# Causal masks as half-row products, a transposed maximum split over three engines, and FP4 rounding by the exponent

## What was changed

Three things. First, in the causal stages each 128x128 mask product becomes two products of 64 rows: one half of the identity's rows times one half of the mask's, on rows 0 to 63 for even heads and 64 to 127 for odd heads, and the half whose mask is zero in half its columns is cut to 64 columns. Second, of the four VectorE operations on the transposed maxima, the first (negate and round to bf16) goes to ScalarE, the second (the remainder) stays on VectorE in a step `tail` behind `M1`, and the third and fourth go to GpSimd. Third, FP4 rounding: the comparisons against seven midpoints are replaced by adding and subtracting 1.5 * 2^22 times the value's power of two (at least 1).

```diff
+    both = lambda a: np.tile(a.reshape(2, 64, P).transpose(1, 0, 2), (2, 1, 1))
+    c["ident_half"], c["mask_half"] = both(c["identb"]), both(c["mask_qk"])
+    c["mask_half2"] = both(np.where(row > col, NEG, 0.0).astype(bf))
...
-        STEPS = "M0 E0 turn M1 E1 E2 M2 A E3 V0 M3 E4 B V1 M4 V2 M5 C output".split()
+        STEPS = "M0 E0 turn M1 tail E1 E2 M2 A E3 V0 M3 E4 B V1 M4 V2 M5 C output".split()
...
                 if causal:
-                    for j in range(j0, j0 + k):
-                        at = slot * U + 512 * (j % 2) + w * ((j - j0) // 2) + qt * P
-                        mm = pe.matmul(ps[:, at:at + P], identb[:, :], mqk[:, :], start=False, stop=True,
-                                       skip_group_check=True)
+                    for z in range(2):
+                        for j in range(j0, j0 + k):
+                            at, r = slot * U + 512 * (j % 2) + w * ((j - j0) // 2) + qt * P, 64 * (j % 2)
+                            mm = pe.matmul(ps[:, at + 64 * z:at + P], halves[r:r + 64, z, :], mqk[r:r + 64, z, 64 * z:P],
+                                           start=False, stop=z == 1, skip_group_check=True)
...
                 if causal:
-                    for j, kt, c in eunits[e]:
-                        at = slot * U + c
-                        mm = pe.matmul(ps[:, at:at + P], identb[:, :], mkq[:, :], start=False, stop=True,
-                                       skip_group_check=True)
+                    for z in range(2):
+                        for j, kt, c in eunits[e]:
+                            at, r, w = slot * U + c, 64 * (j % 2), 64 * (z + 1)
+                            mm = pe.matmul(ps[:, at:at + w], halves[r:r + 64, z, :], mkq[r:r + 64, z, 0:w],
+                                           start=False, stop=z == 1, skip_group_check=True)
...
                 if step == "turn":
-                    pe.wait_ge(nm_ready, n + 3)
+                    pe.wait_ge(nm_rest, n + 2)
...
+            # ScalarE
+            def turn(n, p):
+                act.wait_ge(m_ps, n + 1)
+                act.wait_ge(nm_in, 96 * n + 1)
+                nc.scalar.activation(nm[:, p, 0, :], misc[0:HG * T, 0:P], ACT.Copy, scale=-1.0).then_inc(nm_hi, 1)
...
+            # GpSimd
+            def turn(n, p):
+                pool.wait_ge(nm_rest, n + 1)
+                stand_alone(pool, st.tick)
+                nc.gpsimd.tensor_copy(nm[:, p, 1, :], nrest[:, :]).then_inc(nm_mid, 1)
+                pool.wait_ge(nm_mid, n + 1)
+                nc.gpsimd.tensor_tensor(nm[:, p, 2, :], nrest[:, :], nm[:, p, 1, :], ALU.subtract).then_inc(nm_ready, 1)
...
             # VectorE
             def turn(n, p):
-                link, _ = chain(dve, nm_step, 3 * n)
-                dve.wait_ge(m_ps, n + 1)
+                dve.wait_ge(nm_hi, n + 1)
                 dve.wait_ge(nm_ready, n + 1)
-                dve.wait_ge(nm_in, 96 * n + 1)
-                link(nc.vector.tensor_scalar(nm[:, p, 0, :], mT, -1.0, None, ALU.mult))
-                link(nc.vector.scalar_tensor_tensor(out=nrest[:, :], in0=mT, scalar=-1.0, in1=nm[:, p, 0, :],
-                                                    op0=ALU.mult, op1=ALU.subtract))
-                link(nc.vector.tensor_copy(nm[:, p, 1, :], nrest[:, :]))
-                nc.vector.tensor_tensor(nm[:, p, 2, :], nrest[:, :], nm[:, p, 1, :], ALU.subtract).then_inc(nm_ready, 1)
+                nc.vector.scalar_tensor_tensor(out=nrest[:, :], in0=misc[0:HG * T, 0:P], scalar=-1.0, in1=nm[:, p, 0, :],
+                                               op0=ALU.mult, op1=ALU.subtract).then_inc(nm_rest, 1)
...
-                        elif step == "turn":
+                        elif step == "tail":
                             turn(n + 1, (g + 1) % 2)
...
             # fp4_ffn, quantise, on VectorE
             link(nc.vector.reciprocal(rsc[0:r, 0:n], scl[0:r, 0:n]))
+            link(nc.vector.tensor_scalar(rsc[0:r, 0:n], rsc[0:r, 0:n], 1.0 - 2.0 ** -23, None, ALU.mult))
             link(nc.vector.tensor_tensor(V, s3, bc(rsc), ALU.mult))
-            link(nc.vector.tensor_scalar(bits(A), bits(V), 0x7FFFFFFF, None, ALU.bitwise_and))
-            gt = lambda out, m, into: nc.vector.scalar_tensor_tensor(out=out, in0=A, scalar=m, in1=into,
-                                                                     op0=ALU.is_gt, op1=ALU.add)
-            link(nc.vector.tensor_scalar(C0, A, 5.0, 2.0, ALU.is_gt, ALU.mult))
-            link(gt(C0, 3.5, C0))
-            link(gt(C0, 2.5, C0))
-            link(nc.vector.tensor_scalar(C1, A, 1.75, None, ALU.is_gt))
-            link(gt(C1, 1.25, C1))
-            link(gt(C1, 0.75, C1))
-            link(gt(C1, 0.25, C1))
-            link(nc.vector.scalar_tensor_tensor(out=C1, in0=C0, scalar=2.0, in1=C1, op0=ALU.mult, op1=ALU.add))
-            link(nc.vector.scalar_tensor_tensor(out=C1, in0=C1, scalar=0.5, in1=bc(scl), op0=ALU.mult, op1=ALU.mult))
-            link(nc.vector.tensor_scalar(bits(V), bits(V), -0x80000000, None, ALU.bitwise_and))
-            return nc.vector.tensor_tensor(bits(d3), bits(C1), bits(V), ALU.bitwise_or)
+            link(nc.vector.tensor_scalar(bits(A), bits(V), 0x7F800000, None, ALU.bitwise_and))
+            link(nc.vector.tensor_scalar(A, A, 1.0, 1.5 * 2.0 ** 22, ALU.max, ALU.mult))
+            link(nc.vector.tensor_tensor(V, V, A, ALU.add))
+            link(nc.vector.tensor_tensor(V, V, A, ALU.subtract))
+            return nc.vector.tensor_tensor(d3, V, bc(scl), ALU.mult)
```

More of the change, by code:

```diff
@@ L163, in narrow_head_attention @@
     if causal:
-        STEPS = "M0 E0 turn M1 E1 E2 M2 A E3 V0 M3 E4 B V1 M4 V2 M5 C output".split()
+        STEPS = "M0 E0 turn M1 tail E1 E2 M2 A E3 V0 M3 E4 B V1 M4 V2 M5 C output".split()
     else:
-        STEPS = "M0 E0 turn M1 E1 M2 E2 A M3 E3 V0 E4 B M4 E5 V1 C M5 E6 E7 V2 D M6 V3 M7 output".split()
+        STEPS = "M0 E0 turn M1 tail E1 M2 E2 A M3 E3 V0 E4 B M4 E5 V1 C M5 E6 E7 V2 D M6 V3 M7 output".split()
     lastv = [s for s in STEPS if s[0] == "V"][-1]
@@ L185, in narrow_head_attention @@
         wq_s, wk_s, wv_s, wo_s = sb("wq", [P, D]), sb("wk", [P, D]), sb("wv", [P, D]), sb("wo", [P, D])
-        identf, identb = sb("identf", [P, P]), sb("identb", [P, P], BF16)
-        mqk, mkq = sb("mqk", [P, P], BF16), sb("mkq", [P, P], BF16)
+        identf = sb("identf", [P, P])
+        halves, mqk, mkq = (sb(x, [P, 2, P], BF16) for x in ("halves", "mqk", "mkq"))
         headsum = sb("headsum", [P, H] if normed else [P, 1])
@@ L216, in narrow_head_attention @@
         stacked = sem("stacked"); stack_in = sem("stack_in"); s1_ready = sem("s1_ready"); mx_done = sem("mx_done")
-        m_ps = sem("m_ps"); nm_step = sem("nm_step"); nm_ready = sem("nm_ready"); nm_in = sem("nm_in")
+        m_ps = sem("m_ps"); nm_hi = sem("nm_hi"); nm_rest = sem("nm_rest"); nm_mid = sem("nm_mid"); nm_ready = sem("nm_ready"); nm_in = sem("nm_in")
         st_ready = sem("st_ready"); exp_done = sem("exp_done"); pv_done = sem("pv_done")
@@ L224, in narrow_head_attention @@
         loads = [(wq_s[:, :], wq), (wk_s[:, :], wk), (wv_s[:, :], wv), (identf[:, :], d["identf"]),
-                 (identb[:, :], d["identb"]), (mqk[:, :], d["mask_qk"]), (mkq[:, :], d["mask_kq"])]
+                 (halves[:, :, :], d["ident_half"]), (mqk[:, :, :], d["mask_half"]),
+                 (mkq[:, :, :], d["mask_half2"])]
         for p in range(2):
@@ L408, in _ @@
             pe.wait_ge(mx_done, 2 * NM)
-            pe.wait_ge(nm_ready, 2)
+            pe.wait_ge(nm_rest, 1)
             def batch(b, p):
@@ L507, in project @@
                     nc.scalar.activation(V[:, p, :, 0:HS], misc.rearrange("p (a e) -> p a e", e=HS), ACT.Copy).then_inc(v_out, 1)
+            def turn(n, p):
+                act.wait_ge(m_ps, n + 1)
+                act.wait_ge(nm_in, 96 * n + 1)
+                nc.scalar.activation(nm[:, p, 0, :], misc[0:HG * T, 0:P], ACT.Copy, scale=-1.0).then_inc(nm_hi, 1)
             for what, m in FIRST:
                 project(what, m, 0)
+            turn(0, 0)
             def batch(b, p):
@@ L515, in batch @@
                     for step in STEPS:
-                        if step[0] == "E" and step in slot_of:
+                        if step == "turn":
+                            turn(n + 1, (g + 1) % 2)
+                        elif step[0] == "E" and step in slot_of:
                             e = int(step[1:])
@@ L540, in _, with split @@
             nc.gpsimd.memset(V[:, :, :, HS + 1:VW], 0.0).then_inc(v_set, 1)
-            def batch(n):
+            def split(n):
                 for i in range(2):
@@ L550, in batch @@
                     nc.gpsimd.tensor_tensor(part[:, i, 2, :], rest[:, i, :], part[:, i, 1, :], ALU.subtract).then_inc(low, 1)
-            with pool.Fori(0, NB + 2) as n:
-                batch(n)
+            def turn(n, p):
[4 more added lines that the diff above has]
```

(32 more changed lines are left out.)

## The program it belongs to

```python
# L1 and L2: 16 heads of size 8, causal (L2 with a linear position bias)
scores = jnp.einsum('bhqd,bhkd->bhqk', q, k) / scale
scores = jnp.where(causal, scores, -jnp.inf)
attn = jax.nn.softmax(scores, axis=-1)
# L3: the same with normalised q and k, not causal

# the feed-forward part of L1: blocks of 16 rounded to FP4, for x, the hidden h and the three weights
def fp4_quant_dequant(x):
    scale = jnp.maximum(jnp.max(jnp.abs(xb), axis=-1, keepdims=True) / 6.0, 1e-12)
    xn = xb / scale
    idx = jnp.searchsorted(_MID, jnp.abs(xn))        # _MID  = .25 .75 1.25 1.75 2.5 3.5 5
    return _GRID[idx] * jnp.sign(xn) * scale         # _GRID = 0 .5 1 1.5 2 3 4 6
```

## The kernel as it stood

| | before |
|---|---|
| time, median of 3 | 7890.85 us (7888.56 to 7904.31) |
| the profiled execution's own time / span | 7889.35 us / 7887.6 us |
| busy: PE / DVE / ACT / POOL | 72% / 61% / 28% / 14% |
| stretch 3250 to 3900 us (`fp4_ffn`): PE / DVE / ACT busy of 650 us | 216.57 / 547.24 / 71.89 us |
| stretch 4504.31 to 4516.90 us (one group with masks): PE / DVE / ACT busy of 12.59 us | 11.62 / 8.90 / 6.67 us |
| stretch 7200 to 7500 us (without masks): PE / DVE / ACT busy of 300 us | 237.82 / 196.36 / 169.69 us |

### One profiled run, no edit

How to read it: one execution, slowest core, us unless ns; L and a number is a source line. 1 busy time by engine, 2 the same in 40 slices (tenths; PEclk the granted TensorE clock), 3 DMA queues, 4 the chain that set the end, 5 groups by cost and what they waited for, 6 DMA issues and landing times. The chain is left out here.

```text
span 7887.6 us, 99107 instructions
## 1 busy us (share of the span) xinstructions
PE 5650.7 (72%) x32450; PEld 2632.6 (33%) x32450; DVE 4777.4 (61%) x7398; ACT 2235.1 (28%) x2726; POOL 1140.6 (14%) x820
## 2 busy tenths in 40 slices
PE   5558888888888888233368887612788854877777
PEld 2224444444444444122233333411333321222222
DVE  4546556666666666788846666641566654666666
ACT  0012212122121122011134443100344421555555
POOL 0012222222222222000000000035000000000000
PEclk7769889899898998666679998755899975787877
DMA  1034444444444444100022222212222222111121
GB/s 34 28 62 65 61 62 66 66 67 61 60 67 65 67 64 60 24 16 20 15 86 81 85 83 81 75 37 47 83 83 84 80 77 69 48 60 59 49 64 53
DMA packets 496727, 475.87 MB, mean 60 GB/s; under 512 B 70684, under 2 KB 432196, under 8 KB 486532
## 3 DMA queue, kind: packets, MB, share of 16 engines
q1 hardware_dynamic: 489240, 467.56, 28.8%
q0 software_dynamic: 7296, 5.45, 0.5%
HBM read 168.11 MB, written 146.03 MB: 40 GB/s over the span
## 5 line engine op out<-in xcount | busy, mean ns | idle before, releaser
L598 DVE TENSOR_REDUCE a_mx<-a_ps 128x2 f32<-128x1024 f32 (+2 forms) x1320 | 1446.7, 1112 | 685.5 <-PE a_ps L358 467.7
L522 ACT ACTIVATE a_PT<-a_ps 128x1024 f32<-128x1024 f32 x1152 | 1156.5, 1023 | 928.5 <-PE a_ps L370 621.5
L843 PE MATMUL a_ps<-a_qs,a_ks 65*128 65x512 f32 (+3 forms) x2048 | 813.5, 518 | 313.0 <-DMA a_qs<-a_nm 313.0
L960 ACT ACTIVATE a_PT<-a_ps 128x1024 f32<-128x1024 f32 x320 | 326.5, 1020 | 1605.4 <-PE a_ps L845 1605.4
L456 PE MATMUL a_ps<-a_PT,a_V 128*32 128x512 f32 (+3 forms) x6144 | 697.2, 543 | 13.9 <-ACT a_PT L522 12.3
L353 PE MATMUL a_ps<-a_ks,a_qs 48*128 48x512 bf16 (+7 forms) x3168 | 529.7, 359 | 156.5 <-DVE a_mx L598 98.1
L365 PE MATMUL a_ps<-a_qs,a_ks 51*128 51x512 bf16 (+7 forms) x3072 | 500.5, 370 | 172.3 <-DVE a_mx L598 159.2
L1017 DVE TENSOR_REDUCE a_mx<-a_ps 128x2 f32<-128x768 f32 (+3 forms) x390 | 398.8, 1043 | 309.1 <-PE a_ps L836 308.9
L843 PEld LDWEIGHTS a_ps<-a_qs,a_ks 65*128 65x128 f32 x2048 | 369.3, 218 | 636.5 <-DMA a_qs<-a_nm 345.4
L1072 DVE RECIPROCAL a_rec<-a_ps 128x512 f32<-128x512 f32 x128 | 429.7, 3357 | 131.9 <-PE a_ps L858 129.7
L548 POOL CAST a_part<-a_rest 128x512 bf16<-128x512 f32 x108 | 66.0, 611 | 2841.5 <-DVE a_rest L577 1617.5
(11 more groups left out here) (253 smaller groups left out, 8972.9 us busy)
## 6 DMA issues: line engine op xcount, KB each, us to landing
stack<-a_part SPq DMA_DIRECT2D x648, 128.0 KB, 1.8
a_qs<-stack SPq DMA_DIRECT2D x102, 384.0 KB
a_ks<-stack SPq DMA_DIRECT2D x102, 384.0 KB
a_qs<-a_rot SPq DMA_DIRECT2D x132, 256.0 KB, 4.9
a_ks<-a_rot SPq DMA_DIRECT2D x132, 256.0 KB, 5.7
a_khh<-a_hi SPq DMA_DIRECT2D x264, 128.0 KB, 7.7
a_qs<-a_nm SPq DMA_DIRECT2D x1170, 2.0 KB
a_XT<-xnT SPq DMA_DIRECT2D x71, 256.0 KB, 10.4
```

Source lines behind the costliest of these rows:

```text
L522: nc.scalar.activation(PT[:, g % 2, e, :], ps[:, at:at + U], ACT.Exp, scale=scale).then_inc(exp_done, 1)
L598: nc.vector.tensor_reduce(out, src, AX.X, ALU.max).then_inc(mx_done, 1)
L843: pe.matmul(ps[:, a:a + S - kt * P], ks[0:K2, h, kt * P:(kt + 1) * P], qs[0:K2, h, kt * P:S], start=(a % 512 == 0), stop=False, skip_group ...
L960: nc.scalar.activation(PT[:, int(s[1:]), :], ps[:, at:at + U], ACT.Exp, scale=scale).then_inc(act_read, 1)
```

## On the chip

The edit saved 4.8% of the run time.

The changed kernel takes 7512.93 us (median; 7508.72 to 7517.87) beside 7889.7 us before (7888.33 to 7904.31): a ratio of 0.9519, 95% interval 0.9502 to 0.9535. That is 377 us less; 432 us less was forecast.

| | before | after | less | forecast |
|---|---|---|---|---|
| end of the FP4 stage | 3955.6 us | 3701.9 us | 253.7 us | 220 us |
| L1 attention (masks), first to last sequence's end | 766.1 us, 51.07 a sequence | 716.5 us, 47.77 | 49.6 us | 192 us |
| L2 attention (masks), first to last sequence's end | 787.2 us, 52.48 a sequence | 761.9 us, 50.79 | 25.3 us | (both) |
| L3 attention (no masks), first to last sequence's end | 1126.2 us, 75.08 a sequence | 1075.3 us, 71.69 | 50.9 us | 20 us |

A forecast was written before the change was run, and what follows sets the result against it. The prediction took VectorE to bound the FP4 stage and TensorE's time to matter in the masked stages. FP4 220, masks 128, turn 64 and the stage without masks 20 sum to 432 us less: 7459 us, range 7340 to 7590.

The forecast's parts named there:

- FP4, 220 us, by counting VectorE's passes: FP4 stage, bound by VectorE: fewer passes on hidden part, x and weights save 220 us, nearly all on the path.
- The estimate for x by its columns: FP4 stage, passes on x: 512 columns instead of 1408, so 0.36 of the hidden part's gain, 58 us.
- the weights, named without a number: FP4 stage: the weights' passes go too, counted within the 220 us without a size of their own.
- Masks, 1.0 us a group: Masked attention stages: half-row masks avoid 0.1 us changes between masks and scores; 1.0 us a group, 128 us in all.
- the forecast's way to a slower kernel: Masked stages: each half product waits 0.1 us for its forerunner in the same bank; 7937 us, chance of slower 0.03.
- Turn, 0.5 us a group: Masked stages: the turn holds the second maximum back 1.08 us; shortening it saves 0.5 us a group, 64 us.
- The sum, 64 groups in each masked stage times that: Two masked stages: per-group gains times 64 groups in each give 128 us for masks and 64 us for turn.
- The stage without masks, 20 us: Attention stage without masks: it has the same turn but more slack, so the shorter turn saves 20 us.
- more slack: Stage without masks: the turn was said to hold it back less than the masked stages, hence only 20 us.

## Review

### Why the forecast held in direction and missed in its terms

The main cause of the measured outcome is the FP4 stage, which ends 253.7 us earlier and makes two thirds of the 377 us. The rest comes from the attention stages. There the masked ones gave 75 us over thirty sequences where 192 us was forecast, because TensorE now waits, in the third group of each sequence, for the reload of the next sequence's rows and runs at a lower clock after it: with half of the reload left out the changed kernel took 7353.73 us instead of 7512.93 us, and the kernel before, with the same half left out, 7891.9 us beside 7886.89 us. That the total came within 55 us of the forecast is in part luck: FP4 and the stage without masks gave 65 us more than forecast and the masked stages 117 us less.

- *FP4, 220 us, by counting VectorE's passes:* right in mechanism and a little small. A sequence went from 44.65 to 29.81 us, 14.8 us. VectorE's busy time accounts for 13.8 us of it, since each pass costs 1.63 or 0.89 us as before and seven fewer large ones run for each of x and the hidden part. The estimate for x by its columns was low (69 us instead of 58 us in sixteen sequences, as a pass on x costs 0.69 or 0.43 us), and the weights, named without a number, gave 14.8 us: the time from VectorE's first pass on them to its first on the sequences went from 47.2 to 32.4 us. FP4 rounding was not run alone; its worth is read from the stage's end in the two traces.
- *Masks, 1.0 us a group, because passing between half-row and full-row products costs 0.1 us:* the mechanism is in the trace. A unit of four heads with its masks went from 0.65 to 0.40 us, and scores in front of a mask from 0.32 to 0.22 us. With the masks alone, the second group of an L1 sequence fell from 10.85 to 9.99 us, 0.9 us. Half products on the two halves of the rows run side by side, eight in 0.18 us, so they did not cost as much as whole ones, nor wait for their forerunners, as the forecast's way to a slower kernel had it.
- *Turn, 0.5 us a group:* together with the masks a group went from 10.27 to 8.62 us, 1.65 us where 1.5 us was forecast. Alone the turn gave the second group 0.1 us (10.85 to 10.74 us), and behind the masks 0.8 us (9.99 to 9.23 us). With the masks alone the kernel took 7794.88 us beside 7886.89 us, with TensorE's waits for VectorE's maxima up from 36.2 to 66.0 us in one stage; with the turn alone it took 7852.93 us.
- *The sum, 64 groups in each masked stage times that:* this step failed. It took a group's gain as the stage's gain and looked for slack only for the maxima. The reload of 1.5 MB has to land between the start of a sequence and its third group, took 14.3 us from its issue, and cost nothing as long as the first two groups lasted 27.8 us (L1, on average). With these two down to 23.0 us, TensorE waited 2.5 us for it, then 1.2 us for the maxima's rows behind it, and after that ran for some 6 us at a granted clock of 0.50. So the third group went from 12.6 to 15.6 us instead of to the 11.6 us that it took with the reload halved. With that, both masked stages together gained 200 us, so the group's gain had been sized well.
- *The stage without masks, 20 us:* too small; it gave 50.9 us, 0.85 us a group. The forecast took 0.3 us a group for "more slack", but there the maxima set TensorE's pace. Its waits for them over fifteen sequences, before and after:

```profile
PE a_ps L365 <- DVE a_mx L598: 144.5, 135, 1.9
```

```profile
PE a_ps L370 <- DVE a_mx L632: 70.8, 107, 1.9
```

With the turn changed alone the stage without masks gave 29.5 us, with sequences of 69.3 and 77.5 us in turn at granted clocks of 0.88 and 0.74 (0.79 in the changed kernel), so its size hangs on the clock as well.

An attempt to put the loss down to the reload's late start failed. With the residual's loads moved out of its way the time stayed at 7514.13 us, with the wait still in the trace. With the reload issued by ScalarE the wait for it went, and others came instead, for exponentials and for the maxima's rows, at 7528.58 us. So it is shown that half of the reload's bytes cost the two masked stages 125 us (59 and 66 us), by waits and by the clock behind them. Of the other 34 us that leaving them out gave, some 15 us lie in L2's feed-forward stage, where this reload does not run, and are not explained. Whether some order of the transfers would avoid the cost stays open. A reload cut by heads, with only the first groups' rows ahead, was not tried.

### What to carry to other kernels

Before a gain inside a loop is multiplied by the loop's count, list what else must be done once in each round, above all loads for the next round, and compare its time from issue to landing with the shortened round. Waits of 2.5 and 1.2 us on TensorE cost more than their length here, as its matmuls came back at a granted clock of 0.50. Two changes on two engines that hold each other, here TensorE's masks and VectorE's turn, can each look small alone: the worth of the pair is seen only with both and with the next limit out of the way.

### What the runs showed of the hardware

Eight products on 64 rows (four of 128 and four of 64 columns), half of them on each half of TensorE's rows, took 0.18 us between starts, and scores on half rows followed at once, while a change to or from products on all 128 rows cost 0.1 us. Six transfers of 2 KB made TensorE wait up to 6.5 us while a reload of 1.5 MB ran from another engine's queue. The same 318 matmuls of a sequence were busy for 54.3 us at a mean granted clock of 0.88 and for 64.3 us at 0.74, in turn from one sequence to the next.
